# Bf16 matmuls with unread results in two gaps of TensorE at the ending of a graph network

**Profiler page.** One profiled execution on the slowest core, in us unless ns is written; L12 is line 12 of the kernel. 1 busy time (PEld: TensorE's weight loads), 2 busy tenths in 40 slices (PEclk: granted clock), 3 DMA queues, 4 the chain that ended last, 5 costly groups with the idle time before them and its releaser, 6 DMA issues.

```text
span 1380.4 us, 25994 instructions
## 1 busy us (share of the span) xinstructions
PE 1342.0 (97%) x8986; PEld 1170.2 (85%) x8986; DVE 1067.4 (77%) x3419; ACT 1046.3 (76%) x1709; POOL 682.7 (49%) x585
## 2 busy tenths in 40 slices
PE   4999999999999999999999999999999999999986
PEld 2888888888888888898888888888888888888885
DVE  6888767778786886878878696877878778687674
ACT  3788777787787877887788787877777787787765
POOL 3243543554554364546645463365645545464654
PEclk9999999999999999999999999999999999999998
DMA  8210001021101000021210101011220000002011
GB/s 277 82 47 9 9 16 27 9 62 59 36 13 31 9 28 9 13 85 43 62 32 5 31 13 32 8 47 43 60 68 9 28 16 13 23 13 70 1 40 65
DMA packets 61872, 53.21 MB, mean 39 GB/s; under 512 B 19720, under 2 KB 59948, under 8 KB 61740
## 3 DMA queue, kind: packets, MB, share of 16 engines
q1 hardware_dynamic: 61740, 51.54, 13.0%
HBM read 30.56 MB, written 8.39 MB: 28 GB/s over the span
## 4 chain that ended last, share of the span: by engine, by line
PE 92%; DVE 2%; POOL 1%; DMA 1%; ACT 1%; issue 1%; ACTq 0%; DVEq 0%; POOLq 0%
PE ff L954 13%; PE hid L944 13%; PE ff L958 13%; PE ff L956 13%; PE hid L946 12%; PE hid L945 12%; PE big L1137 4%; PE side L1088 3%; PE big L1148 3%; PE big L1049 2%; PE side L1165 1%; DMA xb<-in_x_dram 1%; PE ff L1088 1%; PE side L1118 1%; DVE unread L1387 1%
## 5 line engine op out<-in xcount | busy, mean ns | idle before, releaser
L645 ACT ACTIVATE gh<-hid,cols 128x512 fp32r<-128x512 f32 x384 | 265.1, 690 | 254.3 <-PE hid L946 247.9
L954 PE MATMUL ff<-w2h,gh 128*128 128x256 f32 x1536 | 442.2, 288 | 3.1 <-DVE gl L1413 3.1
L958 PE MATMUL ff<-w2h,gl 128*128 128x256 f32 x1536 | 434.3, 283 | 0.0
L956 PE MATMUL ff<-w2l,gh 128*128 128x256 f32 x1536 | 432.5, 282 | 0.0
L1413 DVE TENSOR_TENSOR gl<-hid,gh 128x512 fp32r<-128x512 f32 x336 | 230.3, 687 | 111.2 <-ACT hid L646 110.7
L944 PE MATMUL hid<-hth,w1h 128*128 128x512 f32 x768 | 311.7, 406 | 3.0 <-DVE htl L1640 3.0
L954 PEld LDWEIGHTS ff<-w2h,gh 128*128 128x128 f32 x1536 | 289.6, 189 | 25.2 <-DVE gl L1413 12.8
L946 PE MATMUL hid<-hth,w1l 128*128 128x512 f32 x768 | 303.7, 395 | 0.0
L945 PE MATMUL hid<-htl,w1h 128*128 128x512 f32 x768 | 303.3, 395 | 0.0
L956 PEld LDWEIGHTS ff<-w2l,gh 128*128 128x128 f32 x1536 | 289.8, 189 | 6.3
L958 PEld LDWEIGHTS ff<-w2h,gl 128*128 128x128 f32 x1536 | 289.2, 188 | 0.0
(11 more groups left out here) (130 smaller groups left out, 2221.6 us busy)
## 6 DMA issues: line engine op xcount, KB each, us to landing
xs<-xb SPq DMA_DIRECT2D x96, 128.0 KB, 2.4
u<-in_x_dram SPq DMA_DIRECT2D x16, 512.0 KB, 4.9
xb<-in_x_dram SPq DMA_DIRECT2D x15, 512.0 KB, 3.8
out_dram<-u SPq DMA_DIRECT2D x12, 512.0 KB, 3.2
u<-in_L_gnn_W_dram SPq DMA_DIRECT2D x3, 1024.0 KB, 7.1
wh<-in_L_gnn_W_dram SPq DMA_DIRECT2D x3, 1024.0 KB, 7.1
adj_a<-in_adj_dram SPq DMA_DIRECT2D x16, 128.0 KB, 4.3
adj_t<-in_adj_dram SPq DMA_DIRECT2D x16, 128.0 KB, 2.3
```

The source lines that it names most:

```text
L645: act.activation(gh[:, m % 4], hid[:, m % 2], ACT.Gelu, bias=cols[:, c:c + 1])
L954: pe.matmul(ff[:, t], gh[:, m % 4, n], w2h[:, l, m], start=(m == 0 and t % 2 == 0), stop=False, skip_group_check=True)
L956: pe.matmul(ff[:, t], gh[:, m % 4, n], w2l[:, l, m], start=False, stop=False, skip_group_check=True)
L958: a = pe.matmul(ff[:, t], gl[:, m % 4, n], w2h[:, l, m], start=False, stop=(m == M - 1), skip_group_check=True)
```

**Timings so far.**

| what | before |
|---|---|
| median of three runs | 1383.71 us |
| profiled execution | 1382.23 us, span 1380.4 us |
| TensorE busy | 1342.0 us (97%) |
| VectorE / ScalarE / GpSimd busy | 1067.4 / 1046.3 / 682.7 us |
| last MLP matmul starts | 1330.64 us |
| granted TensorE clock, 1330.0 to 1341.2 us | 1.00 |
| 1341.2 to 1341.6 / to 1348.0 / to 1348.4 us | 0.90 / 0.50 / 0.57 |
| 1348.4 to 1375.0 us | 1.00 |
| GpSimd's `gpw` for the second attention product of the ending | 1342.27 to 1343.31 us |
| weight load of an edge product (L1066) | 95 to 98 ns |

**Computes.**

```python
for l in range(3):
    si = x @ attn_w[l, :d]; sj = x @ attn_w[l, d:]
    scores = leaky(si[:, :, None] + sj[:, None, :] + attn_b[l])
    attn = softmax(where(mask, scores, -inf))
    h = layernorm(x + einsum('bij,bjd->bid', attn, x), g1[l], beta1[l])
    ff = gelu(h @ W1[l] + b1[l]) @ W2[l] + b2[l]      # 256 -> 1024 -> 256
    x = layernorm(h + ff, g2[l], beta2[l])
u = layernorm(x_in + x)
Wh = u @ W
e = where(adj > 0, leaky(Wh @ a1 [:, :, None] + Wh @ a2 [:, None, :]), -9e15)
out = layernorm(u + leaky(einsum('bij,bjf->bif', softmax(e, axis=1), Wh)))
```

**Patch.** A function `stay_busy(n)` issues n matmuls of a bf16 identity by itself (128 columns each), written to a part of the PSUM tile `hid` that nobody reads; `u_turn` writes over it later. It waits for a semaphore that tells that the last use of `hid` by the MLP is over. It is called with 28 behind the first `au` of the ending, and with 25 behind the first `wu`.

```diff
+                def stay_busy(n):
+                    pe.wait_ge(S["gl_ready"], upto(jobs - 1, M))
+                    for _ in range(n):
+                        pe.matmul(hid[:, 1, 0:P], ident_b[:], ident_b[:], start=True, stop=True)
+
...
                 if j.tail:
                     at(0, au)
+                    stay_busy(28)
                     at(0, gat_pairs)
                     at(0, wu)
+                    stay_busy(25)
                     at(0, u_turn)
                     at(0, tail_scores)
                     at(1, au)
```

**Effect.** New time over old: 0.9981, so close to no change.

Over 20 runs of each, the kernel with the change took 1379.41 us (median, 1377.83 to 1383.34) and the kernel before 1381.62 us (1379.10 to 1384.43). The ratio is 0.9981, 95% interval 0.9975 to 0.9987: about 0.2% faster. The three runs shown ahead of the prediction (median 1383.71 us) are among these twenty, and all three are among the six slowest of them. A stretch in which the granted clock stands at 0.50 (1.2 GHz) instead of 1.00 (2.4 GHz) is called a fall from here on.

The account below looks back on a forecast made before the run. The prediction took TensorE's short pieces, gaps and half-clock stretch to carry most of the ending's chain. It placed the gain between 1.3 and 3.05 us, nearer the full one, giving 1381.3 us, range 1380.0 to 1383.5.

Parts of the forecast that it names:

- the saving of a fall: Score products and attention product behind the transposes of u: full clock instead of half saves 1.62 + 1.43 = 3.05 us.
- the fillers fit: At 56 ns each, fillers take 1.57 us of the 1.66 us gap and 1.40 of 1.49, delaying nothing.
- way to slower: Ending's gaps: fillers take about 0.1 us each, overflow by 1.1 and 1.0 us, clock still falls: 1385.8 us; slower 0.05.
- the gain passes downstream: Behind the score products: next attention weights from GpSimd are ready at 1343.3 us, before the score products would end (1343.9).
- the postponed fall: Fall moves into the attention product and projection: 3.4 us at half clock costs 1.7 us, gain 1.3 us; nearly even odds.
- third gap: Ahead of the two-column matmuls in the ending: 0.74 us of idle TensorE stays and may let the clock fall later.
- the level of the time: Whole kernel: predicted at 1381.3 us, range 1380.0 to 1383.5.
- a compromise between two outcomes: Ending: gain placed between 3.05 us (clock holds) and 1.3 us (fall postponed), nearer the full one, at nearly even odds.

**Why the prediction was right about the mechanism and wrong about the time.**

**Main cause of the measured gain.** The ending is all that runs from the first attention product behind the last MLP matmul to the end of the span. In the kernel before, TensorE's granted clock fell there from 1.00 (2.4 GHz) to 0.50 (1.2 GHz), in a gap of 0.74 us that follows, with the transposes of u between, on one of 1.49 us. It stayed low through one group of score products (3.57 us) and one attention product (3.46 us). In the profiled execution with the fillers (the matmuls with unread results) the clock holds and the two take 1.95 and 2.03 us. Both are on the chain of waits, and the ending shrinks from 49.6 to 46.7 us. Fillers in the second gap alone, behind the projection, gave a ratio of 0.9986 (0.9977 to 0.9996), in the first gap alone, behind the attention product, 0.9995 (0.9986 to 1.0003), both together 0.9981 (0.9975 to 0.9987). So the gap behind the projection seems to carry most of it, though the first two intervals overlap. The gaps are not all of it: with no filler at all, and the score products widened from 2 to 128 columns, the ratio was 0.9979 (0.9970 to 0.9988), and a fall in the ending lasted 3.4 us where it had been 6.8.

**Right: the saving of a fall.** The prediction compared the two slow products with the same products one round later and expected 1.62 + 1.43 = 3.05 us. Measured, they saved 1.62 and 1.43 us and the ending 3.0 us.

**Right: the fillers fit.** The estimate of 56 ns each met 55.7 ns measured, and the work behind started at the same distance as before. The Trainium skill, "TensorE: Matmul & The Clock Gate", section "Wait — 56ns, not 53.3ns?", gives 55.6 ns from start to start for 128 columns at the full clock; this trace agrees. With twice the fillers, the transposes came 2.45 us later and the ratio was 1.0005 (0.9996 to 1.0013): past the gap, fillers cost what they take. As 53 more of them take 2.95 us, about 0.25 us had been to spare in each gap, where the prediction had 0.1. The prediction's way to slower, in which the weight loads of 95 to 98 ns are not hidden and the fillers overflow the gaps (1385.8 us), did not come about.

**Right: the gain passes downstream.** No engine behind held it up; the attention product started 1.81 us behind the score products, without a wait.

**Right in kind, too narrow in its cause: the postponed fall.** The prediction feared that a fall is merely moved into the attention product, for about 3.4 us at half clock and a loss of 1.7 us, and named a third gap, of 0.74 us between the transposes and the score products, with the two-column products behind it. Such falls do occur. With this gap filled as well, the clock still fell behind the score products, for 3.4 us; the attention product took 3.51 us instead of 2.03, the ending was 1.4 us longer, and the ratio was 0.9989 (0.9981 to 0.9998), no better than without. With the gap left and the score products widened to 128 columns, beside the fillers, no fall was seen in the ending, all 11 runs had spans of 1376.3 to 1377.1 us, and the ratio was 0.9974 (0.9965 to 0.9983). So the two-column products matter for this fall, and the third gap isn't needed for it. The profile of before held a sign of it: the clock did not come back while they ran.

**Wrong: the level of the time.** The forecast of 1381.3 us was 2.4 us below the median of before as then known, 1383.71; measured over 20 runs the medians differ by 2.2 us. The size of the gain was right, and yet the time, 1379.41 us, lies below the range of 1380.0 to 1383.5. The step that failed is taking 1383.71 us, the middle of three runs, as the level of the kernel before: over 20 runs it is 1381.62, and all three were among the six slowest. What the times do from run to run is seen in the traces. The clock of before was 0.50 between 31.4 and 36.0 us as well, near the start of the kernel, and in the profiled execution of after it was 1.00 there, where both do the same work; the ending began 1.3 us earlier. The Trainium skill, "TensorE: Matmul & The Clock Gate", section "What's actually happening", says that the number of matmuls that one and the same kernel runs at the low clock varies from run to run. The executions here agree in kind: in eight profiled ones, alike up to the ending, the fall near the start lasted 6.8, 3.4 or 0 us.

**That 2.4 came so close to 2.2 us is partly luck.** It was a compromise between two outcomes for all runs, the full 3.05 us and 1.3 us with the fall postponed; the runs with the change seem to be a mixture of both. The ending began between 1329.4 and 1331.2 us in the eight profiled executions, so falls near the start explain spans from 1376.1 to about 1377.9 us. Yet 9 of the 20 runs with the change had longer ones, up to 1381.5 us, and with the score products widened to 128 columns none of 11 had. It fits that a fall in the ending took part of the gain in these 9. It is not shown for any of them, as none has a profile, and falls at the start, in the ending and behind the last matmul show in the same mean clock.

**What to carry to other kernels.**

Where TensorE's work comes in short pieces on the chain, look at the granted clock by windows and compare each group with its twin at full clock: the difference is what holding the clock is worth, and fillers that stay inside a gap are free, while past it they cost their full time (55.7 ns for 128 columns here). Look also at very narrow matmuls that take as long as wide ones: widening the score products to 128 columns, with no filler at all, gave a ratio of 0.9979 (0.9970 to 0.9988), and the 53 fillers 0.9981 (0.9975 to 0.9987). For a kernel whose clock falls by chance, three runs don't fix its level; take a ratio over many, and look whether the profiled execution had one of the falls.

**What was unexpected of the hardware.**

A stretch of two-column matmuls, 16 in 1.95 us, with TensorE busy throughout, was followed by a fall to 1.2 GHz even where TensorE had had no gap longer than 0.1 us in the 12 us ahead. That was so in the one execution with all three gaps filled; in the profiled execution of the change the same products were followed by none in either round. With 128 columns the 16 products took 2.05 us at the full clock, and no fall set in behind them in the two executions profiled. In the ending a fall lasted 3.4 us in five of the profiled executions (two of them had two such falls) and 6.8 us in that of before, where both the long gap and the narrow products were there; with the gaps kept and the products widened, it lasted 3.4 us and hit the score products alone (3.54 us, then 2.14 us for the attention product).
